# A graph network's message pairs in layer one: one scaled product less on ScalarE, two more on VectorE, one transpose on TensorE; and 12 instead of 10 dense turns at the head of layer two

## The diff under test

In the mixed pairs of layer one ScalarE makes only the product of the first half. VectorE takes all four bases of the second half, so that `msg` is the whole sum, and TensorE transposes it in one pass instead of adding two operands by matmuls with the identity. The semaphore `shared` is split by half, and TensorE no longer waits for it. `DFIRST` gives layer two 12 dense turns at its head, and so 48 mixed pairs and 50 plain ones. The first turn of plain pairs is taken out of its loop.

```diff
--- before.py
+++ after.py
@@ -36,8 +36,9 @@
 TAIL = N - NBLK * BLK - TAILQ * P
 NBUF = 2
 DTURNS = NBLK // G
-DFIRST = (4, 10)
+DFIRST = (4, 12)
 MIXED = tuple(DTURNS - d for d in DFIRST)
+ONE = 4 * MIXED[0]
 HALVES = 2 * NBLK + 2
 
 PARTS = 3
@@ -212,7 +213,7 @@
         gt_made = sem("gt_made")
         gt_moved = sem("gt_moved")
         gt_rest = sem("gt_rest")
-        shared = sem("shared")
+        shared = [sem(f"shared{h}") for h in range(2)]
         based = sem("based")
         linked = sem("linked")
         msg_t = sem("msg_t")
@@ -646,15 +647,18 @@
                 nc.vector.tensor_tensor(gT_lo[:, s, :, :], gT[:, s, :, :], gT_hi[:, s, :, :].bitcast(F32),
                                         ALU.subtract).then_inc(gt_rest, 1)
 
-            def messages(s, k, half):
+            def messages(s, k, half, two):
 
 
                 wait(dve, based, k * 2 + (1 + half))
                 if half == 0:
                     wait(dve, coef_set, k + 1)
                     wait(dve, msg_t, k - 1)
-                wait(dve, shared, k * 2 + (half + 1))
-                for b in range(half * NB // 2, (half + 1) * NB // 2 - 1):
+                    wait(dve, shared[0], k + 1)
+                elif two:
+                    wait(dve, shared[1], k + (1 - ONE))
+                given = half == 0 or two
+                for b in range(half * NB // 2, (half + 1) * NB // 2 - given):
                     for j in range(2):
                         cf = coef_now[:, s, j * NB + b:j * NB + b + 1]
                         o = msg[:, s, j, :]
@@ -665,7 +669,7 @@
                             dve.wait_ge(linked, k * 16 + before)
                         i = nc.vector.scalar_tensor_tensor(out=o, in0=y, scalar=cf, in1=sofar,
                                                            op0=ALU.mult, op1=ALU.add)
-                        i.then_inc(linked, 2 if b % (NB // 2) == NB // 2 - 2 else 1)
+                        i.then_inc(linked, 2 if given and b % (NB // 2) == NB // 2 - 2 else 1)
 
             def scan(c, s, k, first):
 
@@ -734,16 +738,16 @@
                             wait(dve, y_out[j // 2], t * 16 + y_total(0))
                         move_y(t * 4 + (H + i - 1), j // 2, j % 2 * Q)
 
-                def step_m(it, u, a_, m_, c_, dense=None, l=l, K=K):
+                def step_m(it, u, a_, m_, c_, dense=None, two=True, l=l, K=K):
 
                     if m_:
-                        messages((u + 1) % 2, it * G + (K + u - 1), 0)
+                        messages((u + 1) % 2, it * G + (K + u - 1), 0, two)
                     if a_:
                         split_rows(u % 2, it * G + (K + u))
                     if dense:
                         dense_half(*dense)
                     if m_:
-                        messages((u + 1) % 2, it * G + (K + u - 1), 1)
+                        messages((u + 1) % 2, it * G + (K + u - 1), 1, two)
                     if c_:
                         scan(it * U + (2 * u - 4), u % 2, it * G + (K + u - 2), isinstance(it, int) and it * G + u == 2)
 
@@ -759,7 +763,7 @@
                 def mixed(q, first=False):
                     for i in range(4):
                         step_m(q * 2 + i // 2, i % 2, True, not first or i > 0, not first or i > 1,
-                               (q + DFIRST[l], i) if l else None)
+                               (q + DFIRST[l], i) if l else None, l > 0)
 
                 mixed(0, True)
                 if l == 0:
@@ -776,7 +780,9 @@
                     dve.wait_ge(y_out[0], y_total(1) - 16)
                     move_y(h, 0, 0)
                     move_y(h + 1, 0, Q, TAILQ - Q, TAIL)
-                with dve.Fori(2 * MIXED[l], TURNS) as it:
+                for u in range(G):
+                    step_m(2 * MIXED[l], u, True, True, True, None, l > 0 or u > 0)
+                with dve.Fori(2 * MIXED[l] + 1, TURNS) as it:
                     for u in range(G):
                         step_m(it, u, True, True, True)
                 step_m(TURNS, 0, False, True, True)
@@ -895,7 +901,7 @@
                             wait(act, y_out[j // 2], t * 16)
                         move_y(h - 1, j // 2, j % 2 * Q)
 
-                def step_m(it, u, next_, a_, d_, dense=None, b_=True, l=l, K=K, H=H):
+                def step_m(it, u, next_, a_, d_, dense=None, b_=True, two=True, l=l, K=K, H=H):
 
                     p = it * G + u
                     k = it * G + (K + u)
@@ -914,7 +920,7 @@
                         move_run(it * G + (u - LAG), k - LAG)
                     if dense:
                         dense_half(*dense)
-                    if b_:
+                    if b_ and two:
                         make_shares((u + 1) % 2, k - 1, 1)
                     if a_:
                         set_coef(l, p, u % 2, k)
@@ -932,7 +938,7 @@
                     for j in range(2):
                         i = nc.scalar.activation(share[:, s, half, j, :], ps_b[half][:, j, NB // 2 - 1, :], ACT.Copy,
                                                  scale=coef_now[:, s, j * NB + b:j * NB + b + 1])
-                    i.then_inc(shared, 1)
+                    i.then_inc(shared[half], 1)
 
                 if l:
                     act.wait_ge(based, 2 * PAIRS)
@@ -943,7 +949,7 @@
 
                 def mixed(q, first=False):
                     for i in range(4):
-                        step_m(q * 2 + i // 2, i % 2, True, True, not first, (q + DFIRST[l], i), not first or i > 0)
+                        step_m(q * 2 + i // 2, i % 2, True, True, not first, (q + DFIRST[l], i), not first or i > 0, l > 0)
 
                 if l == 0:
                     act.dma_start(xin[:, 0, :, :], node_block(0, 0)).then_inc(x_in[0], 16)
@@ -981,7 +987,9 @@
                     act.wait_ge(y_out[0], y_total(0) - 16)
                     move_y(h, 0, 0)
                     move_y(h + 1, 0, Q, TAILQ - Q, TAIL)
-                with act.Fori(2 * MIXED[l], TURNS - 1) as it:
+                for u in range(G):
+                    step_m(2 * MIXED[l], u, True, True, True, None, True, l > 0 or u > 0)
+                with act.Fori(2 * MIXED[l] + 1, TURNS - 1) as it:
                     for u in range(G):
                         step_m(it, u, True, True, True)
                 for u in range(G):
@@ -1128,7 +1136,6 @@
 
                     wait(pe, gt_moved, k + 1)
                     wait(pe, linked, k * 16 - (8 if half == 0 else 0))
-                    wait(pe, shared, k * 2 + (half - 1))
                     w = NB // 2 * D
                     hi = basis_hi[:, half * w:(half + 1) * w]
                     lo = basis_lo[:, half * w:(half + 1) * w]
@@ -1141,7 +1148,7 @@
                         i = nc.tensor.matmul(o[j], gT_lo[:, s, j, :], hi, start=False, stop=True)
                     i.then_inc(based, 1)
 
-                def step_m(it, u, a_, b_, c_, d_, dense=None, l=l, K=K, H=H):
+                def step_m(it, u, a_, b_, c_, d_, dense=None, two=True, l=l, K=K, H=H):
 
 
                     k = it * G + (K + u)
@@ -1168,12 +1175,14 @@
                         times_bases(k - 1, 1 - s, 1)
                     if c_:
                         wait(pe, linked, k * 16 - 16)
-                        wait(pe, shared, k * 2 - 2)
                         wait(pe, scanned, k - 2)
                         for j in range(2):
-                            nc.tensor.matmul(ps_m[:, j, :], msg[:, s, j, :], ident[:, :], start=True, stop=False)
-                            i = nc.tensor.matmul(ps_m[:, j, :], share[:, s, 1, j, :], ident[:, :],
-                                                 start=False, stop=True)
+                            if two:
+                                nc.tensor.matmul(ps_m[:, j, :], msg[:, s, j, :], ident[:, :], start=True, stop=False)
+                                i = nc.tensor.matmul(ps_m[:, j, :], share[:, s, 1, j, :], ident[:, :],
+                                                     start=False, stop=True)
+                            else:
+                                i = nc.tensor.transpose(ps_m[:, j, :], msg[:, s, j, :], ident[:, :])
                         i.then_inc(msg_t, 1)
 
                 if l:
@@ -1188,7 +1197,7 @@
                 def mixed(q, first=False):
                     for i in range(4):
                         step_m(q * 2 + i // 2, i % 2, True, not first or i > 0, not first or i > 1, not first,
-                               (q + DFIRST[l], i))
+                               (q + DFIRST[l], i), l > 0)
 
                 mixed(0, True)
                 with pe.Fori(1, MIXED[l]) as q:
@@ -1200,7 +1209,9 @@
                 node_t(h + 1, 0, Q, TAILQ - Q, TAIL)
                 node_mm(l, h, 0)
                 node_mm(l, h + 1, 1, TAILQ - Q, TAIL)
-                with pe.Fori(2 * MIXED[l], TURNS) as it:
+                for u in range(G):
+                    step_m(2 * MIXED[l], u, True, True, True, True, None, l > 0)
+                with pe.Fori(2 * MIXED[l] + 1, TURNS) as it:
```

## What the kernel has to compute

```python
def _rgcn_layer(h, src, dst, rel, basis, w_comp, loop_w, bias):
    W = jnp.einsum('rb,bio->rio', w_comp, basis)            # 16 relations from 8 bases of 128x128
    seg = dst.astype(jnp.int32) * N_REL + rel.astype(jnp.int32)
    agg = jax.ops.segment_sum(h[src], seg, num_segments=N_ENT * N_REL)
    agg = agg.reshape(N_ENT, N_REL, -1)
    msg = jnp.einsum('nri,rio->no', agg, W)
    out = msg + h @ loop_w + bias
    return jax.nn.relu(out)

h = _rgcn_layer(x, src, dst, edge_type_16, basis1, w_comp1, loop_w1, bias1)
h = _rgcn_layer(h, src, dst, edge_type_16, basis2, w_comp2, loop_w2, bias2)
return _layernorm(x + h, axis=-1)
# x: 50000 x 128 float32; 25000 edges, sorted by dst; dst = 50000 * uniform ** 2, so low rows get most edges
```

## The kernel as it stood

| what | us |
|---|---|
| median of 3 runs (lowest, highest) | 1375.72 (1372.55, 1376.2) |
| the profiled execution: time, span | 1372.06, 1370.3 |
| busy in the span: PE, DVE, ACT, POOL | 1108.6, 1081.2, 834.8, 1004.3 |
| scatters, `L490`: busy, idle before | 619.6, 119.4 |
| gathers, `L518`, both layers: busy | 193.1 and 186.6 |
| products of DVE, `L666`, both forms: busy | 540.8 and 118.6 |
| transposing sums, `L1174` and `L1175`: busy | 150.7 and 151.6 |

### Its profile

How to read it: one execution, slowest core, us unless ns; L and a number is a source line. 1 busy time by engine, 2 the same in 40 slices (tenths; PEclk the granted TensorE clock), 3 DMA queues, 4 the chain that set the end, 5 groups by cost and what they waited for, 6 DMA issues and landing times.

```text
span 1370.3 us, 33709 instructions
## 1 busy us (share of the span) xinstructions
PE 1108.6 (81%) x7262; PEld 977.1 (71%) x7262; DVE 1081.2 (79%) x3661; ACT 834.8 (61%) x2494; POOL 1004.3 (73%) x801
## 2 busy tenths in 40 slices
PE   3789999999999999977799999999999999200000
PEld 2778988988988988866688889889888888200000
DVE  3657777777777769943389888888799999996786
ACT  1356666666666665533366656656566666697788
POOL 4766777788888888888677777788888888888100
PEclk9899999999999999999999999999999999755555
DMA  6776544466667664579854544466664447799997
GB/s 161 247 255 208 176 148 155 144 143 131 127 127 142 127 122 36 82 155 259 280 178 146 154 149 145 144 147 128 122 149 48 42 54 212 196 351 360 397 422 298
DMA packets 123758, 242.15 MB, mean 177 GB/s; under 512 B 18610, under 2 KB 76592, under 8 KB 123056
## 3 DMA queue, kind: packets, MB, share of 16 engines
q1 hardware_dynamic: 48368, 180.69, 35.7%
q0 software_dynamic: 69856, 57.85, 29.6%
q10 hardware_dynamic: 5488, 3.15, 0.8%
HBM read 137.06 MB, written 104.56 MB: 176 GB/s over the span
## 4 chain that ended last, share of the span: by engine, by line
PE 69%; DMA 15%; POOL 6%; issue 4%; ACT 2%; DVE 2%; SPq 2%; POOLq 0%; DVEq 0%; ACTq 0%
PE ps_b L1137 12%; PE ps_b L1138 12%; PE ps_b L1141 12%; PE ps_y L1040 11%; POOL nodes L490 6%; DMA nodes<-store,put_i 6%; PE ps_m L1175 6%; PE ps_m L1174 6%; PE ps_x L1029 5%; DMA xin<-nodes 3%; PE ps_g L1158 3%; PE ps_g L1163 3%; DMA store<-nodes 3%; ACT store L1006 2%; DMA xin<-in_x 1%
## 5 line engine op out<-in xcount | busy, mean ns | idle before, releaser
L490 POOL DMA_INDIRECT nodes<-store,put_i x392 | 619.6, 1581 | 119.4 <-issue 96.0
L666 DVE SCALAR_TENSOR_TENSOR msg<-ps_b,coef_now,msg 128x128 f32<-128x128 f32 x1960 | 540.8, 343 | 122.2 <-ACT share L933 118.4
L933 ACT ACTIVATE share<-ps_b,coef_now 128x128 f32<-128x128 f32 x784 | 245.5, 364 | 372.9 <-PE ps_b L1141 368.7
L1137 PE MATMUL ps_b<-basis_hi,gT_hi 128*128 128x512 f32 x784 | 341.6, 436 | 0.0
L1138 PE MATMUL ps_b<-basis_lo,gT_hi 128*128 128x512 f32 x784 | 308.2, 393 | 0.0
L518 POOL DMA_INDIRECT store<-in_x,src_i x196 | 193.1, 985 | 83.7 <-issue 54.6
L1141 PE MATMUL ps_b<-basis_hi,gT_lo 128*128 128x512 f32 x784 | 242.8, 391 | 0.0
L518 POOL DMA_INDIRECT store<-nodes,src_i x196 | 186.6, 952 | 65.5 <-issue 62.2
L1040 PE MATMUL ps_y<-loop_w,xT 128*128 128x128 f32 x1560 | 214.5, 282 | 12.8 <-DVE yout L723 9.5
L1040 PEld LDWEIGHTS ps_y<-loop_w,xT 128*128 128x128 f32 x1560 | 194.9, 196 | 20.7 <-issue 17.6
L1141 PEld LDWEIGHTS ps_b<-basis_hi,gT_lo 128*128 128x128 f32 x784 | 147.4, 188 | 33.2
(11 more groups left out here) (96 smaller groups left out, 1255.3 us busy)
## 6 DMA issues: line engine op xcount, KB each, us to landing
nodes<-yout SPq DMA_DIRECT2D x96, 512.0 KB
store<-in_x SPq DMA_DIRECT2D x39, 640.0 KB, 17.9
store<-nodes SPq DMA_DIRECT2D x39, 640.0 KB, 16.9
out_rows<-store SPq DMA_DIRECT2D x39, 640.0 KB, 17.4
xin<-nodes SPq DMA_DIRECT2D x48, 512.0 KB
xin<-in_x SPq DMA_DIRECT2D x47, 512.0 KB
nodes<-store,put_i POOLq DMA_INDIRECT x392, 3.4
store<-same_d POOLq DMA_DIRECT2D x5, 1152.0 KB, 6.6
```

The lines of the kernel that those rows point to most:

```text
L490: pool.indirect_dma_start(out=nodes[l][:, :], out_offset=bass.IndirectOffsetOnAxis(ap=put_i[:, c:c + 1], axis=0), in_=sums[:, c, :], in_of ...
L666: i = nc.vector.scalar_tensor_tensor(out=o, in0=y, scalar=cf, in1=sofar, op0=ALU.mult, op1=ALU.add)
L933: i = nc.scalar.activation(share[:, s, half, j, :], ps_b[half][:, j, NB // 2 - 1, :], ACT.Copy, scale=coef_now[:, s, j * NB + b:j * NB + b ...
L1137: nc.tensor.matmul(o[j], gT_hi[:, s, j, :], hi, start=True, stop=False)
```

## On the chip

The edit hardly moved the run time (-0.29%).

Over 20 runs of each kernel the changed one takes 1371.24 us in the median (1365.16 to 1374.39) and the one before 1373.86 (1369.4 to 1379.43). The ratio is 0.9971, with a 95% interval of 0.996 to 0.9981: faster by 0.3%, 2.6 us between the medians and 4 by the ratio, where 15 were forecast.

The account below looks back on a forecast made before the run. It took TensorE to bound the mixed pairs beside GpSimd's unshortened scatter and gather chain. Of TensorE's 35 to 45 us earlier end of layer two, only a 15 us DMA hole counted: 1375.7 minus 15 to 16, 1360 us, range 1342 to 1374.

Parts of the forecast that it names:

- The sum: Whole kernel: 1375.7 us minus 15 to 16 us for the DMA hole near the end, giving 1360 us.
- The mixed pair: Layer one's mixed stage: TensorE saves 0.65 us, VectorE gets two products; 4.85 us instead of 5.4, 44 us over 80 pairs.
- GpSimd's chain: Scatters and gathers following each other through both layers, 283.9 to 1273.2 us; nothing in the change shortens them.
- the step that failed: From layer one to layer two's end: the 44 us saved lets TensorE end layer two about 35 to 45 us earlier.
- The two turns up front: Head of layer two: two more dense turns cost 17 us, but gathers freeing only near 653 us limit it anyway.
- The eight pairs turned from mixed to plain: Layer two: each goes from 5.4 us to 4.24, saving 9 us in all.
- The end: Last part, waiting for scatters and DMA: earlier work fills only the 1170 to 1200 us half-rate DMA hole, worth 15 us.
- The rival that was named: Last part: earlier final loads crowd and lengthen the scatters, the hole only moves; 1381 us, chance of slower 0.08.

## Afterwards

### Why the prediction was wrong

The main cause of the outcome, outright: the change shortens layer one by 52.7 us, but the dense turns of layer two could not start before about 573 us, because their block loads stood in SyncE's in-order queue behind the load of layer two's bases, which waits for GpSimd's scatter of chunk 149 to land (near 566 us, in both kernels). TensorE idled 32 us there, and the two dense turns that the change adds up front, 19.1 us where they alone were added, were hidden by nothing. What reached the last scan of layer two was 12.2 us in one trace and 7.7 in another, both of executions quicker than the median, and 2.4 to 4 us of the kernel's time. Without the two turns the same change took 1360.97 us, 0.9908 of the kernel before. With the load of the bases moved behind the first dense turns it took 1351.17 us, 0.9843 instead of 0.9971; the same move in the kernel before made 1.0029 of it.

That the 1371.24 us lie inside the range of 1342 to 1374 is owed to the width of the range: the gain was 2.4 to 4 us where 15 were forecast. The sum also set out from 1375.7 us, the median of three runs, where that of twenty is 1373.86.

**The mixed pair: right in kind, a little short in size.** The prediction took 0.65 us a pair from TensorE (one pass in place of two, and half the operands), added two products to VectorE, and so had 4.85 us a pair in place of 5.4, and 44 us for 80 pairs. Measured are 4.75 us in the middle of the stage, and layer one's last scan at 539.6 us instead of 592.3, that is 52.7. VectorE's share in that stage went from 78% to 98%, so that TensorE and VectorE are now level: one more product of 0.27 us on VectorE would bring it to about 4.9 us a pair, above the 4.75, an estimate.

**GpSimd's chain: right as far as it went, and the step that failed hangs on it.** The prediction held that nothing in the change shortens GpSimd's chain of scatters and gathers. Its scatters run from 282.6 to 1275.1 us in the changed kernel, against 283.9 to 1273.2. But I took the chain for a bound on the gathers and the end alone, and missed that it also gates the start of layer two's dense turns. The step that failed is the path from layer one to layer two: the 44 us of layer one were carried through to "TensorE then ends layer two about 35 to 45 us earlier" with nothing for the wait of layer two's first block load, which took 32 us of them. Measured are 12.2 and 7.7 us. The gate could be read before the change: the waits of SyncE's queue show 54.2 us on GpSimd ahead of the load of the bases, at 565.23 us, with the first block load right behind it. It looked harmless, as TensorE came to that block only at 593.6 us, and it was a wait off the path.

**The two turns up front: the wrong side of the sum.** The prediction set 17 us for the two added dense turns and then discounted them, since "gathers free only near 653 us limit the head anyway". They don't: the first pair of layer two began at 684.9 us before, 30 us after the first gather, so the head itself (the dense turns ahead of layer two's first pair) was the limit; and of the time that was to bring its end below 653 only some 21 us reached its start, at 572.9 us instead of 593.6. Alone, 12 turns instead of 10 brought that pair 19.1 us later, where 17 were reckoned, and made the kernel before 0.5% slower (ratio 1.0048); with the pair change but 10 turns the kernel took 0.9908 of the one before, 12.5 us less. That the forecast of 15 us is near this 12.5 is luck: it came from a limit at the end of the kernel, which did not hold (below). The eight pairs turned from mixed to plain gave 7.5 us in the kernel before and 8.6 in the changed one at the last scan where 9 were reckoned. Only with the load of the bases moved, when 12 turns end at about 651 us, ahead of the first gather at 657.67, do the two turns pay: 1351.17 us against 1357.29 with 10.

**The end: not filled, but moved.** The prediction held that an earlier end of layer two is worth only what fits into a hole in the DMA traffic, 15 us at most. The hole is still there in the changed kernel, at 1160 to 1180 us with 93 GB/s, where that of the kernel before was at 1180 to 1200 with 203. Over eight traces of seven kernels, 41.9 us at the last scan of layer two made 30.2 us of the same executions' times, all within 1.4 us of a line with a slope of 0.70, and no ceiling showed: the kernel with the load moved went 22.3 us below the one before. So this step would have been too low had the one before it been right: 35 to 45 us at 0.70 are 25 to 32 us, an estimate by that line, and not 15. Part of the lost 30% may be in the windows: while scatters run, the DMA engines move about 360 GB/s, and 422 when they are over, so traffic brought forward is paid at the slower rate; that would account for 1 minus 360 over 422, or 15%, an estimate from these rows. What makes the rest was not taken apart.

The rival that was named, final loads that crowd the scatters and a time of 1381 us, did not come about: the last scatter starts 1.9 us later than before in the changed kernel, and 5.8 us later (1279.0) in the one with the moved load, which is the fastest of all.

### What to carry to other kernels

When one engine's stage is shortened, look at what the next stage's first input waits for in its issuing queue, and at what time: an in-order queue with one late wait at its head sets a date for everything behind it, and a wait that cost nothing before becomes the bound. Work moved into a gap pays only if the gap exists at that place once all other gates are counted; the same two dense turns cost 6 us or more in one kernel and gained 6 in another that differs only in where one load is issued and its split made. One trace is one execution: compare its marks with that execution's own time, not with the median of others. Time an edit's parts apart, since two parts of one change can be worth -12.5 and +6.6 us.

### What the runs showed of the hardware

The idle 32 us cost a little twice: in them the granted clock of TensorE fell from 1.00 to 0.50, the lower of the two levels (1.2 GHz), and the first transposes of the head took 1.08 us a group of four, where the kernel without the gap, at a granted clock of 1.00, needs 0.63 for them.

By the distance of their starts in the timelines at a granted clock of 1.00 (from 309 to 316 us), a float32 matmul with the identity of 128 columns takes TensorE 0.22 us in two instructions, and a transpose in one instruction 0.11; a float32r matmul of 512 columns takes 0.23. The count agrees: 160 instructions for the 160 transposes of the 80 mixed pairs, in place of 640 for their 320 matmuls.

With the scatters over, DMA traffic levels off at 421 to 423 GB/s from 1300 to 1320 us in all eight traces. The Trainium skill's page "DMA: Bandwidth & Descriptors", section "Where 436 GB/s comes from", gives 435 GB/s as the ceiling of the fabric and about 358 as HBM's for one core; these windows, which move data between HBM and SBUF, sit near the first figure and above the second, so the measurement decides, and 358 did not bind here.
